# Complex interference with three real products in place of four, weight planes streamed through a ring

**Profile.** One profiled execution on the slowest core, in us unless ns is written; L12 is line 12 of the kernel. 1 busy time (PEld: TensorE's weight loads), 2 busy tenths in 40 slices (PEclk: granted clock), 3 DMA queues, 4 the chain that ended last, 5 costly groups with the idle time before them and its releaser, 6 DMA issues.

```text
span 3037.6 us, 35011 instructions
## 1 busy us (share of the span) xinstructions
PE 2995.1 (99%) x13054; PEld 2279.8 (75%) x13054; DVE 1262.2 (42%) x1717; ACT 1052.6 (35%) x1313; POOL 1044.8 (34%) x526
## 2 busy tenths in 40 slices
PE   9999999999999999999999999999999999999998
PEld 7878888888888888887878888888888744444443
DVE  3140001410014100131048888865233259999962
ACT  2131111331113211133167887853434222222232
POOL 4434444464444444446431211243333511111110
PEclk9999999999999999999999999999999999999999
DMA  4333333253332333325420110134222411111420
GB/s 175 104 97 121 121 111 102 94 175 128 111 100 94 128 120 110 99 98 170 129 83 28 45 38 28 56 93 150 80 86 76 167 35 42 56 52 45 156 76 0
DMA packets 145840, 287.02 MB, mean 94 GB/s; under 512 B 10961, under 2 KB 85969, under 8 KB 144466
## 3 DMA queue, kind: packets, MB, share of 16 engines
q1 hardware_dynamic: 105602, 259.31, 26.5%
q10 hardware_dynamic: 39120, 26.38, 2.7%
q0 software_dynamic: 1024, 0.07, 0.1%
HBM read 240.10 MB, written 45.62 MB: 94 GB/s over the span
## 4 chain that ended last, share of the span: by engine, by line
PE 93%; DVE 5%; issue 1%; ACT 1%; POOL 0%; DMA 0%; ACTq 0%; POOLq 0%
PE ps L315 24%; PE ps L316 24%; PE ps L317 24%; PE ps L1724 14%; PE ps L1664 2%; PE ps L1825 1%; PE ps L1798 1%; DVE hT_hi L1063 1%; DVE hT_lo L1065 1%; PE ps L1837 0%; DVE g_t L1331 0%; DVE u_t L1204 0%; PE ps L1531 0%; PE ps L1785 0%; PE ps L1769 0%
## 5 line engine op out<-in xcount | busy, mean ns | idle before, releaser
L930 POOL TENSOR_TENSOR w_lo<-raw,w_hi 128x1024 fp32r<-128x1024 f32 x272 | 654.3, 2406 | 835.8 <-ACT w_hi L538 723.0
L538 ACT ACTIVATE w_hi<-raw 128x1024 fp32r<-128x1024 f32 x224 | 237.5, 1060 | 929.3 <-PE ps L317 925.1
L315 PE MATMUL ps<-hT_hi,w_lo 128*128 128x512 f32 x1024 | 404.5, 395 | 8.9 <-DVE hT_lo L1065 4.9
L315 PE MATMUL ps<-w_hi,x_lo 128*128 128x512 f32 x1024 | 399.5, 390 | 3.9 <-POOL w_lo L930 3.9
L316 PE MATMUL ps<-w_lo,x_hi 128*128 128x512 f32 x1024 | 399.3, 390 | 0.0
L317 PE MATMUL ps<-w_hi,x_hi 128*128 128x512 f32 x1024 | 399.2, 390 | 0.0
L317 PE MATMUL ps<-hT_hi,w_hi 128*128 128x512 f32 x1024 | 398.7, 389 | 0.0
L316 PE MATMUL ps<-hT_lo,w_hi 128*128 128x512 f32 x1024 | 398.7, 389 | 0.0
L1120 DVE TENSOR_SCALAR stage<-ps,colt 128x512 f32<-128x512 f32 x64 | 48.1, 751 | 607.2 <-PE ps L317 597.2
L1087 DVE TENSOR_TENSOR h<-ps,b1row 128x512 f32<-128x512 f32 x64 | 39.7, 683 | 619.0 <-PE ps L317 619.0
L315 PEld LDWEIGHTS ps<-hT_hi,w_lo 128*128 128x128 f32 x1024 | 192.3, 188 | 54.2 <-DVE hT_lo L1065 12.3
(11 more groups left out here) (183 smaller groups left out, 4896.9 us busy)
## 6 DMA issues: line engine op xcount, KB each, us to landing
raw<-in_w_units SPq DMA_DIRECT2D x272, 512.0 KB, 3.5
raw<-s_T SPq DMA_DIRECT2D x64, 512.0 KB, 4.6
s_T<-stage ACTq DMA_DIRECT2D x64, 256.0 KB, 2.3
at_T<-out_st SPq DMA_DIRECT2D x64, 256.0 KB, 2.3
at_t<-at_T SPq DMA_DIRECT2D x32, 512.0 KB, 3.3
raw<-in_x_units SPq DMA_DIRECT2D x24, 512.0 KB, 4.0
sup_d<-st SPq DMA_DIRECT2D x6, 768.0 KB, 3.7
b1row<-in_b ACTq DMA_DIRECT2D x16, 256.0 KB, 3.6
```

What stands on the lines that cost most here:

```text
L315: pe.matmul(out, ll, rh, start=start, stop=False)
L538: act.activation(w_hi[u_slot(u, static)][:, :], raw[static % RAW][:, :], ACT.Identity).then_inc(hi_done, 1)
L930: pool.tensor_tensor(lo, raw[slot][:, :].rearrange("p (k b) -> p k b", k=2) if len(lo.shape) == 3 else raw[slot][:, :], hi.bitcast(F32), A ...
```

**Timings so far.**

| what | before |
|---|---|
| time, median of 3 runs | 3041.03 us (3040.16 to 3042.28) |
| the profiled execution, its span | 3039.46 us, 3037.6 us |
| PE busy | 2995.1 us (99%) |
| DVE busy | 1262.2 us (42%) |
| ACT busy | 1052.6 us (35%) |
| POOL busy | 1044.8 us (34%) |
| DMA | 287.02 MB, mean 94 GB/s |

**Computes.**

```python
R = jnp.einsum('bnd,ned->bne', attn_r, int_Wr) - jnp.einsum('bnd,ned->bne', attn_i, int_Wi)
I = jnp.einsum('bnd,ned->bne', attn_r, int_Wi) + jnp.einsum('bnd,ned->bne', attn_i, int_Wr)
Ri, Ii = (R[:, :, None, :], I[:, :, None, :])
Rj, Ij = (R[:, None, :, :], I[:, None, :, :])
phase = jnp.arctan2(Ii * Rj - Ri * Ij, Ri * Rj + Ii * Ij)
f = jnp.cos(phase) * strength[..., None]
sup_r = jnp.einsum('bijd,bjd->bd', f, R)
sup_i = jnp.einsum('bijd,bjd->bd', f, I)
# sup is scaled to norm 1, multiplied by the complex matrix meas, and the modulus taken;
# then post_W, a layer norm, a GELU and a three-layer top network end in y (1024 x 1)
```

**Change tried.** Each complex product is made of three real ones: k = Wr (r + i), R = k - (Wr + Wi) i, I = k + (Wi - Wr) r. The plane r + i is made by VectorE in the value stage and stored beside the other two (at_T has three planes); the weight sums of the four slots and of the measurement matrix are made in five of the value tiles through a buffer (prep) and stored to HBM. In the interference stage k goes to a PSUM bank of its own, is copied to SBUF by ScalarE (kept), and is added to R and I by two matmuls with the identity, so that a slot has 12 + 2 matmuls where it had 16. The three weight planes of slot 0 stay in SBUF; the nine of the other slots, 1 MB each, are loaded anew for every tile through five buffers. The negation goes. The first four of the twelve g operations of a half tile move from VectorE to ScalarE, except in the last tile. Behind the stage the load of the post weights is started earlier and that of the top weights later, and one measurement piece has its products in another order.

```diff
-HALF_STEPS = 23
+HALF_STEPS = 19
...
+        planes = [int_a[:, i // 2, i % 2, :, :] for i in range(4)] + [int_b[:, i // 2, i % 2, :, :] for i in range(4)]
+        fixed_w, ring_w = planes[0:3], planes[3:8]
+        meas_r, meas_s, meas_d = fixed_w
...
+                def put(plane, c, src, done):
+                    sp.dma_start(at_T[bass.ds(t, 1), :, :, plane, c, :].rearrange("o n p b -> p (o n) b"),
+                                 src[:, :].rearrange("p (n b) -> p n b", n=N)).then_inc(done, 16)
+
+                for c in range(KD):
+                    sp.wait_ge(wo_evac, t * 8 + c + 1)
+                    put(0, c, out_st[c], at_out[c])
+                for c in range(KD):
+                    sp.wait_ge(wo_evac, t * 8 + KD + c + 1)
+                    put(1, c, out_im[c % 2], at_im[c % 2])
+                    sp.wait_ge(o_sum, t * KD + c + 1)
+                    put(2, c, out_st[c], at_out[c])
...
+            def load_mat(m, hf):
+
+                if m or hf:
+                    sp.wait_ge(prep_out, (2 * m + hf) * 16)
+                sp.dma_start(prep[:, 0:2, :], int_w[m].rearrange("p (e x) -> p e x", e=2)[:, :, hf * PREP:hf * PREP + PREP]).then_inc(prep_in, 16)
+
+            def store_mat(m, hf):
+                sp.wait_ge(prep_step, (2 * m + hf + 1) * 2)
+                sp.dma_start(int_c[m].rearrange("e p x -> p e x")[:, :, hf * PREP:hf * PREP + PREP], prep[:, 1:3, :]).then_inc(prep_out, 16)
...
+            for g in range(N * T):
+                t, n = g // N, g % N
+                for p in range(3):
+                    r = t * 9 + (n - 1) * 3 + p
+                    if n and r + RING < 9 * T:
+                        product_done(g, p)
+                        load_ring(r + RING)
+                    if g == N * T - 2 and p:
+
+                        product_done(g, p)
+                        if p == 1:
+                            for i in range(2):
+                                sp.wait_ge(sup_out[i], 16 + 2 * 16)
+                        for s in range(BT):
+                            load_sup(0, s, (None, 2, 0)[p])
+                if g + 2 < N * T:
+                    load_at((g + 2) // N, (g + 2) % N)
+                if n == 0 and t >= 3:
+                    store_sup(t - 3, (t - 3) % 2)
+                if g == N * T - 3:
+                    for p in range(3):
+                        load_plane(fixed_w[p], N, p, fin_in["meas"])
...
-            sp.dma_start(topz, topz_w.rearrange("p (k d) -> p k d", k=KD)).then_inc(fin_in["topz"], 16)
+            sp.dma_start(post_wt, post_w.rearrange("p (k d) -> p k d", k=KD)).then_inc(fin_in["post"], 16)
...
-            sp.dma_start(post_wt, post_w.rearrange("p (k d) -> p k d", k=KD)).then_inc(fin_in["post"], 16)
+            sp.dma_start(topz, topz_w.rearrange("p (k d) -> p k d", k=KD)).then_inc(fin_in["topz"], 16)
...
-            def negate(t, n):
-                act.wait_ge(at_in[n % 2], t * 32 + n // 2 * 16 + 16)
-                act.activation(at_t[n % 2][:, 2, :, :], at_t[n % 2][:, 1, :, :], ACT.Copy, scale=-1.0).then_inc(neg2, 1)
+            def keep_z(t, n):
+                act.wait_ge(z_first, t * N + n + 1)
+                if not (isinstance(t, int) and t == 0 and n < 2):
+
+                    act.wait_ge(z_mm, t * 8 + 2 * n - 2)
+                act.activation(kept[n % 2][:, :], ps[:, 4 + n % 2, :], ACT.Identity).then_inc(z_kept, 1)
...
+            def first_weights(t, par, hf):
+
+                def st(i, j):
+                    return st_cur[par][:, i * N + j:i * N + j + 1]
+
+                act.wait_ge(cur, t + 1)
+                act.wait_ge(sup_step, t * TILE_STEPS + hf * HALF_STEPS + 8)
+                for j in range(N):
+                    i = (j + 1) % N
+                    act.activation(g_t[:, j, :], pp[:, PAIR[min(i, j), max(i, j)], 0, :], ACT.Identity,
+                                   bias=st(j, j), scale=st(i, j)).then_inc(g_first, 1)
...
+            def weight_sums(t, hf):
+
+                step = (t * 2 - 2 + hf) * 2
+                dve.wait_ge(prep_in, (t * 2 - 1 + hf) * 16)
+                dve.tensor_tensor(prep[:, 2, :], prep[:, 1, :], prep[:, 0, :], ALU.subtract).then_inc(prep_step, 1)
+                dve.wait_ge(prep_step, step + 1)
+                dve.scalar_tensor_tensor(out=prep[:, 1, :], in0=prep[:, 1, :], scalar=-1.0, in1=prep[:, 0, :],
+                                         op0=ALU.mult, op1=ALU.subtract).then_inc(prep_step, 1)
+
+            def output_sums(t):
+                for c in range(KD):
+                    dve.wait_ge(wo_evac, t * 8 + KD + c + 1)
+
+                    dve.wait_ge(at_out[c], t * 32 + 32)
+                    dve.tensor_tensor(out_st[c][:, :], out_im[c % 2][:, :], out_st[c][:, :], ALU.add).then_inc(o_sum, 1)
...
-                if hf == 0:
-                    dve.wait_ge(cur, t + 1)
-                dve.wait_ge(sup_step, base + 8)
-                for d in range(1, N):
...
-                        if d == 1:
-                            dve.tensor_scalar(g_t[:, j, :], f, st(i, j), st(j, j), ALU.mult, ALU.add).then_inc(sup_step, 1)
+                        if d == 2:
+                            dve.wait_ge(g_first, (t * 2 + hf) * N + j + 1)
...
+                g, b, a = N * t + n, n % 2 * 2, at_t[n % 2]
+
+                def weights(p):
+                    if n == 0:
+                        if t == 0:
+                            pe.wait_ge(int_in[p], 16)
+                        return fixed_w[p]
+                    r = t * 9 + (n - 1) * 3 + p
+                    pe.wait_ge(ring_in[r % RING], r // RING * 16 + 16)
+                    return ring_w[r % RING]
+
+                pe.wait_ge(at_in[n % 2], t * 32 + n // 2 * 16 + 16)
+                if g == 0:
                     pe.wait_ge(wo_evac, 8 * T)
-                else:
-
-                    pe.wait_ge(sq_done, t * 4 + n - 1)
-                pe.wait_ge(neg2, t * 4 + n + 1)
+                    pe.wait_ge(o_sum, KD * T)
+                    pe.wait_ge(o_low, 16 * T)
+                if g >= 2:
+
+                    pe.wait_ge(z_kept, g - 1)
+                w = weights(0)
+                for k in range(KD):
+                    last = pe.matmul(ps[:, 4 + n % 2, :], a[:, 2, k, :], w[:, k, :], start=(k == 0), stop=(k == KD - 1))
+                last.then_inc(z_first, 1)
+                if g >= 2:
+
+                    pe.wait_ge(sq_done, g - 1)
                 for e in range(2):
-                    b = n % 2 * 2 + e
-                    for part in range(2):
-
-                        src = part if e else 2 * part
-                        for k in range(KD):
-                            last = pe.matmul(ps[:, b, :], a[:, src, k, :], w[:, part ^ e, k, :],
-                                             start=(part == 0 and k == 0), stop=(part == 1 and k == KD - 1))
-                    last.then_inc(z_mm, 1)
+                    w = weights(1 + e)
+                    for k in range(KD):
+                        last = pe.matmul(ps[:, b + e, :], a[:, 1 - e, k, :], w[:, k, :], start=(k == 0), stop=False)
+                    last.then_inc(z_part, 1)
+
+                pe.wait_ge(z_kept, g + 1)
+                for e in range(2):
+                    pe.matmul(ps[:, b + e, :], ident[:, :], kept[n % 2][:, :], start=False, stop=True).then_inc(z_mm, 1)
...
+                if piece == 4:
+
+                    pe.wait_ge(me_kept, piece)
+                    second(c, piece, x, hf)
+                    pe.wait_ge(sup_sum, BT + last_col)
```

More of the change, by code:

```diff
@@ L51 @@
 RAW = 4
+RING = 5
+MATS = N + 1
+PREP = 2 * D
 SPLIT = 2
@@ L80, with build @@
 ST_A = 16 + HALVES * 2 * (OC + 4) // 2 * 16
-def build(nc, x_units, w_units, b1, cols, eye, mask_d, bv, ids, tbls, int_w, meas_w, post_w, post_b, topz_w, top2_w,
-          s_T, top_part, at_T, sup_d, meas_c, y):
+def build(nc, x_units, w_units, b1, cols, eye, mask_d, bv, ids, tbls, int_w, post_w, post_b, topz_w, top2_w,
+          s_T, top_part, at_T, sup_d, int_c, y):
     with ExitStack() as ctx:
@@ L147, in build @@
         out_st = [sb(f"out_st{i}", [P, 512], F32, val) for i in range(4)]
-        prep = sb("prep", [P, 3, KD * D], F32, val)
+        out_im = [sb(f"out_im{i}", [P, 512], F32, val) for i in range(2)]
+        prep = sb("prep", [P, 3, PREP], F32, val)
         val.close()
@@ L160, in build @@
         st_cur = [sb(f"st_cur{i}", [P, N * N], F32, sup) for i in range(2)]
-        postb = sb("postb", [P, D], F32, sup)
         norm = sb("norm", [P, 4, 2], F32, sup)
@@ L173, in build @@
         zs = sb("zs", [P, 6, W_COLS], BF16, sup)
-        meas_r, meas_s, meas_d = int_a[:, 0, 0, :, :], int_a[:, 0, 1, :, :], int_a[:, 1, 0, :, :]
+        kept = [sb(f"kept{i}", [P, D], F32, sup) for i in range(2)]
+        planes = [int_a[:, i // 2, i % 2, :, :] for i in range(4)] + [int_b[:, i // 2, i % 2, :, :] for i in range(4)]
+        fixed_w, ring_w = planes[0:3], planes[3:8]
+        meas_r, meas_s, meas_d = fixed_w
```

(190 more changed lines are left out.)

20 lines of the change are left out of this document (10 added, 10 removed).

**After the run.** The kernel now needs 1.6% less time.

The changed kernel takes 2991.77 us (median of 4 runs, 2990.90 to 2992.91) beside 3041.53 us of the kernel before in the same series: a ratio of 0.9837, 95% interval 0.9826 to 0.9849, or 49.8 us less. The profiled execution has a span of 2989.1 us, where before it was 3037.6 us, 48.5 us less.

The account below looks back on a forecast made before the run. VectorE was to become the interference stage's limit at 51.0 us a tile; 6.9 us from the first tile, 33.6 us from the others and 5 us behind the stage make about 45 us less: 2996 us, range 2980 to 3012.

Parts of the forecast that it names:

- VectorE is the limit: Interference stage: VectorE, close behind TensorE before the change, becomes the limit, at 51.0 us a tile against TensorE's 48.94 us.
- TensorE's new tile: Interference stage: 112 matmul records a tile in place of 128, so 48.07 us, or 48.94 us with the transposes.
- VectorE's new tile: Interference stage: VectorE sheds 2.75 us, keeps about 50.4 us; with 0.6 us of short waits 51.0 us, saving 33.6 us over seven tiles.
- The first tile: Interference stage: the first tile has no superposition yet and goes at TensorE's 48.1 us, bringing 6.9 us.
- The sums in the value stage: Value stage: the sums fall to a VectorE that is a third busy there, so nothing is counted for them.
- the wait for the post weights: Behind the interference stage: the wait of 4.73 us for the post weights should go, say 5 us gained.
- The streamed planes: Interference stage: 9 x 1.05 MB a tile, in all about 13.4 MB or 262 GB/s; there is room, five buffers give lead.
- The way to 3185 us: Strongest way to a slower time: loads at no more than 175 GB/s, a tile 76 us; chance of slower 0.04.

**Why the prediction was right, and where its terms were off.**

The main cause of the gain: with three products in place of four, TensorE needs 48.94 us a tile where it needed 55.81 us, and falls below what VectorE needs; the stage now goes at VectorE's 50.7 us. That VectorE is the limit was forecast, and is shown by two runs from both sides. With the identity adds left out (the two matmuls a slot that add the first product to R and I, 55 us of TensorE's work in all), the kernel took 2983.0 us, only 8.8 us less than the changed kernel's 2991.8 us, and seven tiles of VectorE took the same 353.85 us. With the moved g operations (the first four strength-weighted sums of each half tile) put back on VectorE, the kernel took 3007.5 us, 15.8 us more, though TensorE's work was unchanged.

The points one by one:

- TensorE's new tile was forecast by counting records: 112 for 128, 48.07 us. The chain of waits shows 12.02 us a slot, 48.07 us.
- VectorE's new tile was forecast as 51.0 us, its busy time before less the moved g operations, with some short waits. Measured were 50.72 us in the middle, and 353.85 / 7 = 50.55 us over the seven, as the first is lighter, 2524.35 - 2474.94 = 49.41 us. That makes 36.2 us where 33.6 us were forecast.
- The first tile was forecast to bring 6.9 us, the four slots of one tile. VectorE first has a full load only after the first slot of the second tile, so five slots came sooner, 5 x 1.72 = 8.6 us. But the stage began 1.9 us later (2411.54 us in place of 2409.61 us), so 6.65 us were left. That they lie near the forecast is luck: the late start is itself the difference of a loss and a gain, the next two points, and the forecast had neither.
- The sums in the value stage were counted as nothing, because VectorE is a third busy there. This step failed. From TensorE's first product of keys and queries (at 1986.61 us before, 1980.98 us after) to its first product of the interference stage it is 423.00 us before and 430.56 us after, 7.6 us more. Most of that is waits for VectorE. The waits of TensorE from 1880 to 2420 us (total, times, longest), before and after:

```profile
PE ps L1664 <- DVE v_t L1216: 0.6, 1, 0.6
```

```profile
PE ps L1757 <- DVE v_t L1292: 6.4, 6, 2.2
```

Five of the six waits, 0.83 us each, stand in the five tiles with weight sums. In one of them the timeline of VectorE shows how: the weight sums stand in its order ahead of the values that TensorE waits for.

```profile
2117.39 2.85 DVE L1301 TENSOR_TENSOR o_lo<-ps,o_hi 64x512 fp32r<-64x512 f32 x4 [2.34 <-ACT o_hi L768]
2120.27 1.23 DVE L1309 TENSOR_TENSOR prep<-prep 128x1024 f32<-128x1024 f32 x1
2121.53 1.22 DVE L1311 SCALAR_TENSOR_TENSOR prep<-prep 128x1024 f32<-128x1024 f32 x1
2122.79 1.29 DVE L1292 TENSOR_TENSOR v_t<-ps,bv_row 128x512 f32<-128x512 f32 x2
```

A low busy share did not help: the 2.5 us of sums came at the one place where VectorE's result was due. The sixth wait, 2.20 us in place of 0.63 us, comes at 2052 us, where VectorE has made the four sums r + i of the first tile (the last ends at 2042.5 us) ahead of a softmax. No run left the sums out, so their part is read from the traces alone, and 1.8 of the 7.6 us are not traced to a wait for VectorE.

- What hid this loss is a part of the change that the forecast had no term for and that the description of the change leaves out: ahead of the first score tile, ScalarE's last store of an encoder output (store_s) now stands behind the split of that tile, and a wait (w_used) is gone.

```diff
-                    if e == 1 and half == HALVES - 1:
-                        store_s(OC - 1, N - 1, KD - 1)
...
-            act.wait_ge(w_used, CREDIT_W + 4 * U_PASS)
             high_s(0, 0)
+            store_s(OC - 1, N - 1, KD - 1, 1, HALVES - 1)
```

In the timeline of ScalarE before, the split (s_hi) waits behind the store, and the store for VectorE:

```profile
1525.69 11.05 ACTq L552 DMA_DIRECT2D s_T<-stage  x2
1536.86 4.27 ACT L654 ACTIVATE s_hi<-raw 128x512 fp32r<-128x512 f32 x8 [11.12 <-DVE stage L1120]
```

and after:

```profile
1526.12 3.24 ACT L703 ACTIVATE s_hi<-raw 128x512 fp32r<-128x512 f32 x6 [0.57 <-issue]
...
1536.15 0.39 ACTq L603 DMA_DIRECT2D s_T<-stage  x1
```

TensorE's wait for the rest of that split (s_lo, made by GpSimd) went from 4.7 us to none, with 0.9 us left for VectorE, and the granted clock behind it, 0.71 from 1541 to 1546 us before, stays at 1.00. At its first product of keys and queries TensorE is 1986.61 - 1980.98 = 5.6 us ahead. This edit was not run alone; in the run with the g operations moved in the kernel before, which lacks it, the wait is still 4.7 us.

- Behind the stage 5 us were forecast from the wait for the post weights. With that load alone put back to its old place, in exchange with the top weights, the kernel took 3000.9 us, 9.1 us more: 4.8 us of wait, and the rest from matmuls at a lower granted clock after it. Between the two kernels' own traces this end of the program brought 4.19 + 1.97 - 0.54 = 5.6 us. The cause was right, the clock's part was not thought of: the 1.97 us are the post layer's first 16 records, which ran at a granted clock of 0.68 from 2918 to 2922 us before and at 1.00 from 2872 to 2879 us after. The Trainium skill, TensorE: Matmul & The Clock Gate, Part 1, says that "the default state is throttled, and activity releases the throttle"; the trace agrees: with the load put back, 0.50 is granted from 2876 to 2880 us, right behind the wait, and 1.00 from 2887 to 2890 us. In this end of the changed kernel the two engines are close to a tie: VectorE's last superposition ends at 2871.16 us, and TensorE's measurement pieces, without a gap since 2811.02 us, at 2871.75 us, when the post layer starts.
- The streamed planes were forecast to arrive in time, and that held: 269 GB/s at 75% of the DMA engines, and in the whole stage one wait of TensorE for a plane, 1.9 us. The way to 3185 us, loads that go no faster than 175 GB/s, did not come about.

Together, the 5.6 us ahead of the value stage, the loss of 7.6 us in it, 8.6 us up to the first superposition, 36.2 us in the seven tiles and 5.6 us behind them make 48.4 of the 48.5 us between the two profiled spans.

The move of the g operations alone, in the kernel before, took 3039.2 us, no difference. So the parts do not add up one by one: against the same 3040.4 us of the kernel before, the change without that move brings 3040.4 - 3007.5 = 33 us, the move alone nothing, and both together 3040.4 - 2991.8 = 49 us.

From 2500 to 2600 us of the changed kernel TensorE reads as 100% busy and VectorE as 98.7%, and yet VectorE sets the pace. TensorE was gaining a lead on VectorE, 50.7 - 48.9 = 1.8 us a tile, and its gaps show only late: it lacks 0.11 us from 2700 to 2750 us and 3.34 us from 2750 to 2800 us. Where it gains more a tile the gaps come sooner. With the g operations back on VectorE it gains 371.90 / 7 - 48.94 = 4.2 us a tile and lacks 2.57 us already from 2600 to 2650 us; without the adds it gains 50.55 - (48.94 - 4 x 1.72) = 8.5 us a tile and lacks 4.59 us from 2500 to 2550 us. The Trainium skill, Perfetto Trace Analysis, Identifying the Most-Contended Engine, takes the busy share of VectorE for a fair measure of how near it is to its limit, and warns against the matmul busy share; the run without the adds agrees, with TensorE's share down to 86% and no change of pace, though the reason that the page names is pipelining, and here it was the lead.

**What to carry to other kernels.**

When the engine that sets the pace is made faster, the gain ends at the next engine's own period, which can be read beforehand: its busy time per tile, less what is moved away, plus its short waits. Moving work off that second engine was worth nothing before and nearly its full length afterwards (15.8 us, from 18 us of operations), so the two edits belong together. Work put on an engine with a low busy share still costs if it stands in that engine's order just ahead of a result that the limiting engine waits for. A total that comes out right can hide a loss and a gain that nobody forecast; comparing the time between two fixed points of the program, before and after, shows them.

**What had not been expected of the hardware.**

A short idle stretch of TensorE could cost about as much again as it lasted. In the changed kernel TensorE waits 3.46 us ahead of the first measurement piece, and the eight records behind it take 6.61 us where the next pieces take 3.43 us, 3.2 us more. Behind 1.95 us of wait for a plane, eight records took 5.40 us in place of 3.43 us, at a granted clock of 0.67 from 2800 to 2805 us. In the kernel before, behind 2.67 us of wait for the post weights, 16 records took 8.85 us in place of 6.88 us. The five waits of 0.83 us in the value stage left the clock at 1.00. The busy time by engine at the first of these places, clock before the last two columns:

```profile
2811.00:2814.00 3.00, 2.98 (x4) 1.45 (x5) 3.00 (x2) 2.90 (x6) 2.36 (x1) 0.50 0.02 5
2814.00:2817.00 3.00, 3.00 (x4) 1.06 (x4) 2.97 (x8) 0.77 (x2) 0.00 (x0) 0.51 0.00 0
2817.00:2820.00 3.00, 3.00 (x8) 1.33 (x7) 2.97 (x5) 0.60 (x1) 0.00 (x0) 1.00 0.00 0
```

The granted clock is 0.50 (1.2 GHz) for the first records and 1.00 (2.4 GHz) after them.

The one late plane came, as the trace reads, from the order in one queue, which bunched the loads; no run tried another order. In the timeline of SyncE the store of a superposition waits for GpSimd's sum (L1111), and the loads of planes stand behind it:

```profile
2750.80 12.85 SPq L463 DMA_DIRECT2D at_t<-at_T  x2
2775.87 0.32 SPq L506 DMA_DIRECT2D sup_d<-st  x1
2776.23 0.43 SPq L469 DMA_DIRECT2D int_b<-int_c  x1
```

While the store waits nothing is moved, 0 GB/s from 2769 to 2776 us. After the store eight loads of 1 MB and less are started within 5 us. They fill the DMA engines, 426 GB/s from 2781 to 2798 us, and the plane started at 2780.57 us lands 18.95 us later, when TensorE has already waited 1.9 us for it.
